# GpSimd held behind VectorE's choice instructions, and a second input tile scaled by ScalarE, in a two-layer kernel

### What is the reference?

```python
x = L0_attn_x                                   # (2, 512, 256)
x = x + attention(layernorm(x)) + experts(layernorm(x))
xn = layernorm(x)
# state space part, 16 states n, 256 channels d
dt = softplus(dt_low @ W_dt + b_dt)
h  = exp(dt * A) * h + (dt * xn) * B[n]         # step by step over 512 positions
y  = sum_n h * C[n] + xn * D_skip
# gated network, 1024 hidden values in groups of four
hid = silu(xn @ w_gate) * (xn @ w_up)
hid = hid * (is one of the two largest |hid| of its group)
out = x + y + hid @ w_down
```

### Which lines change?

One input tile more goes from GpSimd to ScalarE, with the counts of the semaphores adapted, and GpSimd gets three waits: before its low-part subtraction for the next tile's comparisons, in phase 2 before its addition of a state for the next tile's count, and in phase 3 before its addition for the next tile's products. `s_cmp` counts seven instructions per tile (four comparisons, three of the count), `s_sparse` the four products.

```diff
@@ gpsimd, scale_inputs
-                        for m in range(1, TB):
+                        for m in range(2, TB):
                             j = b * TB + m
                             pool.tensor_scalar(xbt[:, p % RB, m, :], xdt[:, j, :], crow[:, j, n:n + 1], 1.0,
                                                ALU.mult, ALU.mult).then_inc(xbt_pool, 1)
@@ gpsimd, lo_parts
                         if i > 0:
                             pool.wait_ge(dn_ps, i)
+                        if i + 1 < NT:
+                            pool.wait_ge(s_cmp, 7 * (i + 1) + 4)
                         pool.tensor_tensor(hT_l, hT, hT_h.bitcast(F32),
                                            ALU.subtract).then_inc(ht_lo, 1)
@@ gpsimd, the loop over the units
                         if p + 2 < NU:
                             scale_inputs(p + 2)
+                        if 2 in phases and t + 1 < NT:
+                            pool.wait_ge(s_cmp, 7 * (t + 1) + 7)
+                        if 3 in phases and t + 1 < NT:
+                            pool.wait_ge(s_sparse, 4 * (t + 1) + 4)
                         if p > 0:
                             add_state(p - 1)
@@ tensor, feed
-                            pe.wait_ge(xbt_act, p + 1)
-                            pe.wait_ge(xbt_pool, 3 * p + 3)
+                            pe.wait_ge(xbt_act, 2 * p + 2)
+                            pe.wait_ge(xbt_pool, 2 * p + 2)
@@ scalar, scale_inputs
-                        j = b * TB
-                        act.activation(xbt[:, p % RB, 0, :], xdt[:, j, :], ACT.Copy,
-                                       scale=crow[:, j, n:n + 1]).then_inc(xbt_act, 1)
+                        for m in range(2):
+                            j = b * TB + m
+                            act.activation(xbt[:, p % RB, m, :], xdt[:, j, :], ACT.Copy,
+                                           scale=crow[:, j, n:n + 1]).then_inc(xbt_act, 1)
```

### What does the profiler show before the change?

How to read it: one execution, slowest core, us unless ns; L and a number is a source line. 1 busy time by engine, 2 the same in 40 slices (tenths; PEclk the granted TensorE clock), 3 DMA queues, 4 the chain that set the end, 5 groups by cost and what they waited for, 6 DMA issues and landing times. The chain is left out here.

```text
span 761.3 us, 13583 instructions
## 1 busy us (share of the span) xinstructions
PE 684.5 (90%) x3862; PEld 558.2 (73%) x3863; DVE 605.4 (80%) x1417; ACT 429.0 (56%) x963; POOL 332.5 (44%) x495
## 2 busy tenths in 40 slices
PE   3899999699999987999999989998997779888976
PEld 2788888466666655888888878887876568677865
DVE  7389898655555547888888989887869989999996
ACT  2276666422222215656566665667539668888762
POOL 6011165301001105666666644523207637777763
PEclk9999999899999999999999999999998988999989
DMA  7344354011111104222111211011000000000000
GB/s 250 104 139 153 114 223 167 15 35 56 42 42 47 43 28 113 59 88 77 41 42 55 56 42 43 29 31 40 16 1 0 1 1 1 1 2 28 2 1 28
DMA packets 34980, 42.93 MB, mean 56 GB/s; under 512 B 4720, under 2 KB 31152, under 8 KB 33904
## 3 DMA queue, kind: packets, MB, share of 16 engines
q1 hardware_dynamic: 32336, 35.21, 14.6%
q0 software_dynamic: 2592, 7.08, 2.8%
HBM read 33.10 MB, written 9.18 MB: 56 GB/s over the span
## 5 line engine op out<-in xcount | busy, mean ns | idle before, releaser
L1452 ACT ACTIVATE sc<-sc,nmax 128x128 f32<-128x128 f32 (+3 forms) x128 | 71.4, 559 | 57.6 <-DVE nmax L1519 57.5
L807 PE MATMUL ps<-ew,xT 128*128 x184 | 84.7, 604 | 0.7 <-ACT xT L840 0.4
L2009 DVE TENSOR_TENSOR_SCAN hs<-da,ps 128x512 f32<-128x512 f32 x64 | 74.2, 1198 | 0.4 <-PE ps L1798 0.4
L1528 DVE TENSOR_SCALAR sc<-sc,rrec 128x128 f32<-128x128 f32 (+3 forms) x128 | 64.7, 505 | 4.5
L1378 PE MATMUL ps<-ident,sc 128*128 128x128 f32 x320 | 58.1, 280 | 10.0 <-DVE sc L1528 9.6
L771 POOL DMA_DIRECT2D y_scratch<-e_y x22 | 12.1, 549 | 123.6 <-DVE e_y L870 123.6
L64 POOL TENSOR_SCALAR wq_h<-wq_raw 128x256 fp32r<-128x256 f32 x48 | 19.9, 415 | 103.9 <-PE ps L59 65.7
L1445 ACT ACTIVATE pT_h<-ps 128x128 fp32r<-128x128 f32 (+3 forms) x128 | 55.2, 431 | 16.9 <-PE ps L1378 14.2
L1533 DVE TENSOR_TENSOR pT_l<-ps,pT_h 128x128 fp32r<-128x128 f32 (+3 forms) x128 | 61.6, 484 | 3.1 <-ACT pT_h L1445 0.8
L589 DVE SCALAR_TENSOR_TENSOR index<-irelu,small,index 128x128 f32<-128x128 f32 (+3 forms) x128 | 63.4, 554 | 0.8 <-ACT irelu L565 0.2
L1519 DVE CUSTOM_DVE_ANT_0 sc<-ps,index 128x128 f32<-128x128 f32 (+3 forms) x128 | 60.7, 482 | 3.3 <-PE ps L59 1.1
(11 more groups left out here) (240 smaller groups left out, 2161.8 us busy)
## 6 DMA issues: line engine op xcount, KB each, us to landing
ew<-in_L_experts SPq DMA_DIRECT2D x8, 1536.0 KB
wq_raw<-in_L_attn_wq SPq DMA_DIRECT2D x32, 128.0 KB, 2.2
wo_raw<-in_L_attn_wo SPq DMA_DIRECT2D x32, 128.0 KB, 2.2
slots_scratch<-zero_row SPq DMA_DIRECT2D x1, 2944.0 KB, 10.9
xg<-slots_scratch SPq DMA_DIRECT2D x23, 128.0 KB, 2.0
y_scratch<-e_y POOLq DMA_DIRECT2D x22, 128.0 KB, 2.0
wq_raw<-in_L_attn_wq_idx SPq DMA_DIRECT2D x16, 128.0 KB, 2.3
xg<-in_L_mlp SPq DMA_DIRECT2D x8, 256.0 KB, 2.7
```

The costliest lines, as they stand in the source:

```text
L807: last = pe.matmul(ps[:, bank, :], xT[:, u, k, :], ewf[:, bass.ds(e * WE + (at + k * HE), HE)], start=k == 0, stop=k == KD - 1)
L1452: act.activation(pr[:, u, j, 0:width(j)], sc[:, u, j, 0:width(j)], ACT.Exp, bias=nmax[:, u, j:j + 1], scale=-1.0, accum_out=rowsum[:, u, j ...
L1528: dve.tensor_scalar(pr[:, u, j, 0:width(j)], pr[:, u, j, 0:width(j)], rrec[:, u, j:j + 1], None, ALU.mult).then_inc(pr_ready, 1)
L2009: dve.tensor_tensor_scan(hs[:, p % RH, k, :], da[:, p % RD, k, :], ps[:, DB + k, :], 0.0, ALU.mult, ALU.add).then_inc(s_scan, 1)
```

### How fast was the old version?

| | value |
|---|---|
| time, median of 3 runs | 764.42 us (761.05 to 766.5) |
| profiled execution, its own time / span | 762.93 us / 761.3 us |
| PE busy | 684.5 us (90%) |
| DVE busy | 605.4 us (80%) |
| ACT busy | 429.0 us (56%) |
| POOL busy | 332.5 us (44%) |
| granted clock, mean | 0.97 |

### What happened to the run time?

The kernel now needs 1.1% less time.

The kernel with the change takes 754.69 us (median of 4 runs, 754.02 to 758.14) against 764.16 us of the kernel before: a ratio of 0.9888 with a 95% interval of 0.9841 to 0.9934, 1.1% faster. The profiled execution took 754.34 us, its span is 752.7 us.

What follows compares the result with a forecast made beforehand. The prediction took VectorE to bound the kernel from 580 to 755 us. Waits save 11 us of stretched instructions, ScalarE's second scaling returns 5, net 6 us: 764.4 - 6 = 758.4 us, range 749 to 767.

Steps and rivals of the forecast that it cites:

- What bounds the stage: From 580 to 755 us VectorE bounds the kernel, busy 90% or more in eight of nine slices; its waits sum to some 8 us.
- How the stretching works: VectorE's choice instructions are stretched when GpSimd runs beside them, 18 us over eight tiles; scans are never stretched.
- one pair in the timeline: At 660.7 us a stretched VectorE instruction ends 0.3 us after a GpSimd addition that had begun before it.
- The credit on VectorE: The waits save 4 us in the comparisons, 5 in the counts and 2 in the products: 11 us.
- the mis-sized term: In the final products, 2 us credited of 5 us stretched; the waits don't hold back the scaling of inputs.
- The bill on ScalarE: ScalarE's second scaling fills the four-unit tiles and returns 5 us of the 11 us gained.
- the four-unit tiles: With the second scaling ScalarE's 19.0 us passes VectorE's undisturbed 18.4, so these tiles give only about 0.7 us each.
- from 600 to 632 us: In this stretch VectorE already waits for ScalarE, so the change gives nothing.
- GpSimd's own delay: GpSimd has idle time and its additions are wanted two units later, so its delay should cost little.
- The way to the other side: ScalarE's longer order delays every unit: about 767 us, or 770 if GpSimd's late additions also hold ScalarE.
- extra 13 us: A second scaling on ScalarE costs 0.4 us a unit, 13 us over 32 units.

### Why was the prediction right, and which of its terms were not?

**The forecast.** Predicted were 6 us of gain and 758.4 us, in a range from 749 to 767; measured were 9.5 us and 754.7. The greatest chance, 0.46, stood on a change within 1%, and 0.40 on more than 1% faster; the measured 1.1% with its interval (0.7 to 1.6%) lies on the border of the two.

**The main cause.** The kernel is 9.5 us faster (0.9888 of before) because GpSimd's instructions no longer run beside VectorE's comparisons, counts and products, in a stage that VectorE bounds: from the third tile on it is busy almost without a gap. What these instructions took above their shortest durations fell from 18.6 to 4.5 us. The three waits alone, with GpSimd scaling three tiles as before, gave the whole gain: 753.8 us, 0.9835 of before. The granted clock from the third tile on was 0.94 in it and 0.94 in the kernel before, so the clock is not the cause. ScalarE's second tile alone gave none: 766.4 us, 1.0029. On top of the waits it moves nothing that these runs can tell (754.7 beside 753.8 us, with overlapping intervals): in the profiles the stage's first part is 3.0 us longer with it and the rest 2.4 us shorter, and that rest ran at a higher granted clock (0.98 against 0.94), so that even those 2.4 us are not shown to be the tile's.

**What bounds the stage.** The prediction said VectorE, and that its instructions' own durations count, not its waits. So it was: one tile of four units takes 19.76 us before with 19.73 us of VectorE in it, and 18.52 with 18.48 after.

**How the stretching works.** The prediction read from one pair in the timeline that a VectorE instruction ends shortly after the GpSimd instruction that had begun before it, and took the longest comparison (2.83 us) to come once; it comes twice. The traces bear this out in both directions. With the subtraction's wait taken out of the full change, a comparison that takes 0.68 us alone took 2.86 and ended 0.55 us after GpSimd's end. In the kernel before, GpSimd's subtraction, 2.35 us alone, took 4.1 when it came in the middle of the four comparisons, while the comparisons kept their 0.68. Scans, which read one input from PSUM, took 1.20 us each whatever GpSimd did. The Trainium skill, in "SBUF — State Buffer", section "Who interferes with whom", calls the ports that the two engines share an exclusive lock: a VectorE instruction with two SBUF inputs contends with a GpSimd instruction that reads SBUF, the order of issue decides which of them blocks, and a VectorE instruction with at most one SBUF input, outside the 2-port modes, does not contend. On who contends the trace agrees, with 2.86 against 0.68 us for a comparison and 1.20 us unchanged for the scans. On the order it agrees only in part: GpSimd's subtraction of 4.1 us was also held by comparisons whose recorded start is later than its own.

**The credit on VectorE: 11 us predicted, 14.1 measured.** By part: 4 predicted and 4.4 measured in the comparisons, 5 and 5.6 in the counts, 2 and 4.1 in the products. The last is the mis-sized term. The prediction left GpSimd's scaling of inputs beside the products, since no wait stands directly ahead of it. But GpSimd runs in program order. The scaling that ran beside the products before (664.87 to 666.68 us, with the products at 665.39) comes behind the addition that now waits for the products, so it is held too, and follows that addition at 667.87 us. The scaling ahead of the wait is over at 664.47 us, where the products begin at 665.11. So they take 1.42 us instead of 1.89.

**The bill on ScalarE: 5 us predicted, about 4.5 measured, and wrongly placed.** Of the 14.1 us of stretched time that went, 9.6 came out as a shorter stage. The prediction had ScalarE occupied for 17.4 of 19.8 us a tile and 19.0 with the second scaling, above VectorE's 18.4, and let the four-unit tiles win only 0.7 us each. This is the step that failed. The profiles show ScalarE busy for 16.4 us of such a tile before and 17.96 after, in a tile of 18.5: it fits in, if closely, and the two tiles compared win 1.24 and 1.34 us, all that VectorE saves there. From the third tile on the stage is 10.9 us shorter, for 10.8 us of stretched time saved. The bill comes in the first part of the stage instead, up to the comparisons for the third tile, where ScalarE prepares the second sequence and VectorE waits for it. The prediction expected nothing gained from 600 to 632 us; in fact this first part takes 63.2 us with the full change against 61.8 before, although VectorE's stretched time in it fell by 3.3 us. Of the 4.7 us lost there, 3.0 are ScalarE's second tile: letting ScalarE take it only from the eleventh unit on brought them back (60.2 us; 60.1 with the waits alone). The other 1.6 us or so are lost with the waits alone too, where VectorE saves 3.3 us of stretched time, is idle for 7.6 us instead of 6.0, and wins 1.7. So the total of the bill came out near the prediction by luck: a good part of it was charged to four-unit tiles that paid nothing, and the first part, expected to stay as it was, became longer. On the end time the variant with the late second tile showed nothing certain: 758.0 us, with runs from 752.3 to 758.8 us, and its stage, 180.7 us, was no longer than the 181.3 of the full change.

**GpSimd's own delay.** Predicted to cost little. It holds: with the waits alone GpSimd stood behind VectorE's choice for 34 us in all, and its median, 753.8 us, is the lowest of all kernels measured.

**What the prediction didn't see.** It added up the waits one by one. They don't add up: the wait ahead of the subtraction alone gives 0.9948, the two ahead of the additions alone 0.9998, all three 0.9835. Without the subtraction's wait, the subtraction comes at another time and gets in between two comparisons in five of seven tiles instead of two, and stretched time in the comparisons rises from 6.1 to 12.7 us. With that wait alone left out of the full change the kernel took 767.4 us, 0.4% slower than before.

**The way to the other side.** The prediction's 767 us supposed that all of ScalarE's extra 13 us would show. ScalarE's busy time did rise by 12.2 us (429.0 to 441.2), near the 13 that were predicted, but from the third tile on ScalarE has room. The second tile alone made the kernel 0.3% slower; that is net of 4.1 us less stretched time, presumably because GpSimd has less to run beside the choice.

### What carries over to other kernels?

Where VectorE is full and GpSimd runs beside it, look for VectorE instructions whose maximum is far above their minimum and which end just after a GpSimd instruction; the sum of the excess bounds what ordering the two engines can bring (here 18.6 us, of which 14.1 went and 9.5 came out as time). Hold back the engine that has idle time, and guard the whole run of sensitive instructions: here a wait on one part moved the work into an unguarded part. Remember that a wait also holds everything behind it in program order. Before work goes to a third engine, read that engine's load part by part: here ScalarE had room in the later tiles and cost 3.0 us in the first part of the stage.

### What did the runs show of the hardware?

Who holds whom isn't decided once for a run of VectorE instructions. In the kernel before, GpSimd's subtraction, started 0.01 us after the start of the second of four comparisons, was held until all of them were done (4.09 us instead of 2.35). In the full change without the subtraction's wait, started 0.09 us after the start of the third, it got in ahead of the fourth (2.82 us) and held that one for 2.2 us. Started 0.33 us after the start of the third, in another tile of the same kernel, it had to wait for the fourth again:

```profile
722.95 0.68 DVE L2055 TENSOR_TENSOR f_cmp<-f_mag 128x512 bf16<-128x512 f32 x1
723.55 0.68 DVE L2059 TENSOR_TENSOR f_cmp<-index 128x512 bf16<-128x512 f32 x1
```

```profile
723.28 3.18 POOL L1743 TENSOR_TENSOR kT_l<-xn,kT_h 128x1024 fp32r<-128x1024 f32 x1 [1.65 <-ACT xn L1941]
```

With ScalarE's second tile alone it lost at 0.39 us after the start of the third comparison too, and got in at 0.41 us in another tile. What decides it stays open; no run here isolates it. A held VectorE comparison ended 0.54 to 0.55 us after GpSimd's end, against 0.68 us alone: by these figures, as an estimate, only some 0.13 us of it had passed before it was held.
